# Fused group norm and attention on eight cores: the order of TensorE's passes over the last chunks of a weight product, with one split pass moved to GpSimd

**Trace summary.** The page is one execution under the profiler, slowest core; times in us unless marked ns, Lnnn a source line. Parts: engine busy times, 40 slices in busy tenths (PEclk is TensorE's granted clock), DMA queues, the critical chain, the costliest instruction groups (busy, mean ns, idle before and its releaser), DMA issues.

```text
span 303.7 us, 3352 instructions; the slowest of 8 cores (301.3 to 303.7 us)
## 1 busy us (share of the span) xinstructions
PE 291.8 (96%) x1265; PEld 239.7 (79%) x1265; DVE 215.3 (71%) x415; ACT 108.4 (36%) x159; POOL 2.3 (1%) x7
## 2 busy tenths in 40 slices
PE   6994999999999999999999999999999999999994
PEld 4773888888888888888888888888888888888882
DVE  2579877998589999997898422122899899972232
ACT  3352824212239634722800122222396256300000
POOL 0001000000000000001000000000000000000000
PEclk9997899999999999999999999999999999999999
DMA  6997504064000000003401710000000000033311
GB/s 172 311 339 212 176 7 132 2 197 148 0 2 1 1 0 2 0 0 118 151 11 42 191 46 0 0 2 0 0 0 2 0 1 3 0 125 122 101 69 69
DMA packets 9232, 20.93 MB, mean 69 GB/s; under 512 B 1024, under 2 KB 1280, under 8 KB 9216
## 3 DMA queue, kind: packets, MB, share of 16 engines
q1 hardware_dynamic: 9216, 20.72, 21.8%
HBM read 16.52 MB, written 4.19 MB: 68 GB/s over the span
## 4 chain that ended last, share of the span: by engine, by line
PE 89%; DMA 5%; DVE 3%; SPq 2%; issue 0%; DVEq 0%
PE bank L357 29%; PE bank L332 29%; PE bank L343 14%; PE bank L303 14%; DMA x_in<-x 5%; PE bank L267 3%; DVE stats L496 1%; SPq L153 1%; SPq L159 0%; SPq L156 0%; DVE at_lo L471 0%; DVE aux L720 0%; DVE aux L716 0%; DVE m_lo L471 0%; DVE mean_var L498 0%
## 5 line engine op out<-in xcount | busy, mean ns | idle before, releaser
L357 PE MATMUL bank<-at_hi,yz_hi 128*128 128x512 f32 x128 | 50.0, 390 | 0.0
L357 PE MATMUL bank<-at_lo,yz_hi 128*128 128x512 f32 x128 | 49.8, 389 | 0.0
L357 PE MATMUL bank<-at_hi,yz_lo 128*128 128x512 f32 x128 | 49.8, 389 | 0.0
L332 PE MATMUL bank<-xn_hi,yz_hi 128*128 128x512 f32 x128 | 49.8, 389 | 0.0
L332 PE MATMUL bank<-xn_lo,yz_hi 128*128 128x512 f32 x128 | 49.8, 389 | 0.0
L332 PE MATMUL bank<-xn_hi,yz_lo 128*128 128x512 f32 x128 | 49.8, 389 | 0.0
L411 ACT ACTIVATE score<-bank,r_col 128x512 f32<-128x512 f32 x32 | 21.7, 685 | 37.7 <-PE bank L332 25.9
L471 DVE TENSOR_TENSOR at_lo<-score,at_hi 128x512 fp32r<-128x512 f32 (+1 forms) x37 | 27.8, 755 | 8.0 <-ACT at_hi L370 8.0
L416 ACT ACTIVATE score<-score 128x512 f32<-128x512 f32 x32 | 20.0, 625 | 25.9 <-DVE score L691 25.9
L429 ACT ACTIVATE yz_hi<-bank,u_col 128x512 fp32r<-128x512 f32 x16 | 11.0, 690 | 49.6 <-PE bank L303 49.6
L668 DVE TENSOR_TENSOR bank<-score,bank 128x512 f32<-128x512 f32 x24 | 16.6, 691 | 16.3 <-ACT score L411 15.8
(11 more groups left out here) (84 smaller groups left out, 418.6 us busy)
## 6 DMA issues: line engine op xcount, KB each, us to landing
x_in<-x SPq DMA_DIRECT2D x8, 512.0 KB, 10.0
aux<-x SPq DMA_DIRECT2D x16, 256.0 KB, 3.8
out<-aux SPq DMA_DIRECT2D x15, 256.0 KB, 2.6
score<-w_qk SPq DMA_DIRECT2D x4, 512.0 KB, 7.6
aux<-w_vp SPq DMA_DIRECT2D x3, 512.0 KB, 13.7
score<-wq_t SPq DMA_DIRECT2D x1, 1024.0 KB, 12.7
score<-wk_t SPq DMA_DIRECT2D x1, 1024.0 KB, 5.8
score<-wp SPq DMA_DIRECT2D x1, 1024.0 KB, 6.0
```

Of the source, the lines that this page charges most:

```text
L332: last = pe.matmul(acc(first + S0 + n)[:, :], l, r, start=(k == 0 and m == 0), stop=(k == CT - 1 and m == 2))
L357: last = pe.matmul(acc(first + V0 + n)[:, :], l, r, start=(k == 0 and m == 0), stop=(k == NT - 1 and m == 2))
```

**Old kernel.**

| what | value |
|---|---|
| median of 3 runs | 305.42 us (305.29 to 347.14) |
| profiled execution | 305.48 us, span of its slowest core 303.7 us (cores 301.3 to 303.7) |
| TensorE busy | 291.8 us, 96% of the span |
| VectorE, ScalarE, GpSimd busy | 215.3 us (71%), 108.4 us (36%), 2.3 us (1%) |
| TensorE busy from 22.0 to 27.7 us | 1.10 us of 5.70, mean granted clock 0.84 |
| granted clock from 27.7 to 32.7 us | 0.50 |
| granted clock from 32.7 us to the end | 1.00 |

**Task.**

```python
xg = x.reshape(b, G, c // G, n)                    # 16 images, C = 512, n = 1024, G = 8
mean = xg.mean(axis=(2, 3), keepdims=True)
var = xg.var(axis=(2, 3), keepdims=True)
xn = ((xg - mean) * jax.lax.rsqrt(var + EPS)).reshape(b, c, n)
xn = xn * gamma[:, None] + beta[:, None]
q = jnp.einsum('oc,bcn->bon', wq, xn) + bq[:, None]
k = jnp.einsum('oc,bcn->bon', wk, xn) + bk[:, None]
v = jnp.einsum('oc,bcn->bon', wv, xn) + bv[:, None]
scale = 1.0 / c ** 0.5
attn = jax.nn.softmax(jnp.einsum('bci,bcj->bij', q, k) * scale, axis=-1)
out = jnp.einsum('bcj,bij->bci', v, attn)
out = jnp.einsum('oc,bcn->bon', wp, out) + bp[:, None]
return x + out.reshape(b, c, h, w)
```

**Modification.** N is no longer summed chunk by chunk. The order becomes: chunks 0 and 1 in full, the first group sum, the high pass of chunk 2, the second group sum, the high pass of chunk 3, the low passes of chunk 2, the low passes of chunk 3 bank by bank. The low part of chunk 1 is made by GpSimd, which waits for the high part alone; VectorE makes the other three. On VectorE the drains of M (m_in) move ahead: tile 1 to before the third channel's statistics, tile 2 to before the group mean, tile 3 to before the group variance. The load of wk_t waits for both makers of low parts.

```diff
--- before.py
+++ after.py
@@ -117,6 +117,7 @@
         vectors_ready = sem("vectors_ready")
         qk_hi_ready, qk_lo_ready = sem("qk_hi_ready"), sem("qk_lo_ready")
         vp_hi_ready, vp_lo_ready = sem("vp_hi_ready"), sem("vp_lo_ready")
+        vp_lo_by_pool = sem("vp_lo_by_pool")
         m_filled, m_hi_ready, m_drained = sem("m_filled"), sem("m_hi_ready"), sem("m_drained")
         n_filled, n_hi_ready, n_drained = sem("n_filled"), sem("n_hi_ready"), sem("n_drained")
         y_filled, y_hi_ready, y_drained = sem("y_filled"), sem("y_hi_ready"), sem("y_drained")
@@ -188,7 +189,8 @@
             sp.wait_ge(qk_lo_ready, CT)
             sp.dma_start(wq_t_in, whole(wq_t)).then_inc(wq_t_loaded, 16)
             sp.dma_start(bq_row, bias_rows[0, :].partition_broadcast(P)).then_inc(bias_rows_loaded[0], 16)
-            sp.wait_ge(vp_lo_ready, CT)
+            sp.wait_ge(vp_lo_ready, CT - 1)
+            sp.wait_ge(vp_lo_by_pool, 1)
             sp.dma_start(wk_t_in, whole(wk_t)).then_inc(wk_t_loaded, 16)
             sp.dma_start(bv_row, bias_rows[2, :].partition_broadcast(P)).then_inc(bias_rows_loaded[2], 16)
             sp.wait_ge(vectors_ready, U_DONE)
@@ -219,6 +221,9 @@
         def _(pool):
             pool.memset(half_neg[:, :], -0.5).then_inc(half_ready, 1)
             pool.wait_ge(half_ready, 1)
+            pool.wait_ge(vp_hi_ready, 2)
+            pool.tensor_tensor(parts_lo[:, VP + 1, :], vp_in[1], parts_hi[:, VP + 1, :].bitcast(f32),
+                               ALU.subtract).then_inc(vp_lo_by_pool, 1)
             for b in range(B):
                 pool.wait_ge(side_drained, 2 * b + 2)
                 pool.tensor_tensor(rstd[:, :], var_g[:, :], half_neg[:, :], ALU.pow).then_inc(rstd_ready, 1)
@@ -267,32 +272,49 @@
                 return pe.matmul(banks[t][:, :], l[:, first + k, tile(t)], r[:, first + k, H:2 * H],
                                  start=(k == 0 and m == 0), stop=(k == CT - 1 and m == 2))
 
-            def weight_chunk(banks, first, k, hi_ready, lo_ready, filled):
-                pe.wait_ge(hi_ready, k + 1)
-                if k < CT - 1:
-                    for m in range(3):
-                        if m == 1:
-                            if first == VP and k == 1:
-                                group_sum(0, 0)
-                                group_sum(0, 1)
-                            pe.wait_ge(lo_ready, k + 1)
-                        for t in range(CT):
-                            weight_step(banks, first, k, t, m)
-                else:
-                    pe.wait_ge(lo_ready, k + 1)
-                    for t in range(CT):
-                        for m in range(3):
-                            last = weight_step(banks, first, k, t, m)
-                        last.then_inc(filled, 1)
+            def weight_pass(banks, first, k, m):
+                for t in range(CT):
+                    weight_step(banks, first, k, t, m)
+
+            def last_chunk(banks, first, passes_left, filled):
+                for t in range(CT):
+                    for m in passes_left:
+                        last = weight_step(banks, first, CT - 1, t, m)
+                    last.then_inc(filled, 1)
 
             pe.wait_ge(warm_ready, 1)
             for n in range(WARM_UPS):
                 pe.matmul(n_banks[3][:, :], warm[:, 0:P], warm, start=True, stop=True)
             pe.wait_ge(mean_filled, P // GC)
-            for k in range(CT):
-                weight_chunk(m_banks, QK, k, qk_hi_ready, qk_lo_ready, m_filled)
-            for k in range(CT):
-                weight_chunk(n_banks, VP, k, vp_hi_ready, vp_lo_ready, n_filled)
+            for k in range(CT - 1):
+                pe.wait_ge(qk_hi_ready, k + 1)
+                weight_pass(m_banks, QK, k, 0)
+                pe.wait_ge(qk_lo_ready, k + 1)
+                weight_pass(m_banks, QK, k, 1)
+                weight_pass(m_banks, QK, k, 2)
+            pe.wait_ge(qk_lo_ready, CT)
+            last_chunk(m_banks, QK, (0, 1, 2), m_filled)
+
+            for k in range(2):
+                pe.wait_ge(vp_hi_ready, k + 1)
+                weight_pass(n_banks, VP, k, 0)
+                if k == 0:
+                    pe.wait_ge(vp_lo_ready, 1)
+                else:
+                    pe.wait_ge(vp_lo_by_pool, 1)
+                weight_pass(n_banks, VP, k, 1)
+                weight_pass(n_banks, VP, k, 2)
+            group_sum(0, 0)
+            pe.wait_ge(vp_hi_ready, 3)
+            weight_pass(n_banks, VP, 2, 0)
+            group_sum(0, 1)
+            pe.wait_ge(vp_hi_ready, 4)
+            weight_pass(n_banks, VP, 3, 0)
+            pe.wait_ge(vp_lo_ready, 2)
+            weight_pass(n_banks, VP, 2, 1)
+            weight_pass(n_banks, VP, 2, 2)
+            pe.wait_ge(vp_lo_ready, 3)
+            last_chunk(n_banks, VP, (1, 2), n_filled)
 
             def image(b, more):
                 first = JOBS * b
@@ -610,20 +632,19 @@
             channel_stats(0, 0)
             channel_stats(0, 1)
             m_in(0)
+            m_in(1)
             channel_stats(0, 2)
             channel_stats(0, 3)
             channel_means_out(0)
-            m_in(1)
+            m_in(2)
             group_mean_in(0)
-            vp_lo(1)
+            m_in(3)
             group_var_in(0)
-            m_in(2)
             vp_lo(2)
             scale_shift(0)
             dve.wait_ge(norm_step, NORM_STEPS)
             normalise(DVE_NORMALISES[0])
             vp_lo(3)
-            m_in(3)
             split_xn(0, 0)
             normalise(DVE_NORMALISES[1])
             for c in range(1, CT):
```

**Forecast.** TensorE, busy 96% of the span, was taken to bound the kernel from N on. N ending at 33.1 instead of 37.5 us gave minus 4.3; most of it was expected: 305.4 - 4.0 = 301.4 us, range 300.3 to 303.9.

**After the run.** The kernel now needs 0.85% less time.

The changed kernel takes 302.56 us, against 305.29 us before (medians). In some runs of every kernel the cores of a whole die show a lower granted clock for much of the time, and such runs, or such cores of a profile, are left out throughout. The ratio, which isn't the quotient of the two medians, is 0.9915, with a 95% interval of 0.9891 to 0.9939: a gain of 0.85%, that is 2.6 us, between 1.9 and 3.3. The profiled execution took 302.57 us; its slowest core, core 3, spans 300.8 us.

A forecast was written before the change was run, and what follows sets the result against it.

The forecast's parts named there:

- time won at Y's start is won at the end: From N on TensorE bounds the kernel, so time won at N's end stays won unless a later wait eats it.
- subtracting one end of N from the other: On TensorE, N would end at 33.1 us instead of 37.5: minus 4.3 us.
- the last sixteen matmuls: At N's end, short idle stretches may lower the clock; these would cost twice as much and about 2 us of gain remain.
- forty matmuls: Before, forty of N's matmuls were still to do behind TensorE's idle stretch, the first twelve at a granted clock of 0.50.
- the last low part of N at 31.3 us: VectorE's low part of chunk 3, which ended at 31.94 us, would end some 0.6 us earlier.
- the end of N at 33.1: Only eight matmuls, 1.8 us, would follow the last low part, so N ends at 33.1 us instead of 37.5.
- The first low part of xn: Y needs it; ready at 33.66 us before, it would come over half a microsecond sooner as a drain of M moves.
- the pass end by 23.3 us: GpSimd's low pass, startable at 20.2 us, has 3.1 us to leave the first group sum alone, two and a half times VectorE's duration.
- The strongest way to slower: GpSimd pass over 6 us, then eight half-clock matmuls: first sum 5 us later, N's end beyond 39, time 307.5 us; slower 0.02.

**Why the prediction was right on the way and too high on the size.**

The forecast was 301.4 us, a gain of 4.0; measured were 302.56 us, a gain of 2.6 (1.9 to 3.3). The time lies in its range, the forecast gain above the interval.

**The main cause.** Before, 32 of N's matmuls stood behind a wait for a low part: TensorE did only two small sums from 22.1 to 27.75 us, the first twelve of the 32 then ran at a granted clock of 0.50 (1.2 of 2.4 GHz) on the slowest core, and all of them took 9.7 us. After, TensorE has done 24 of them when the last low part of N is ready, waits 1.4 us for it and has eight left. Y starts 7.27 us behind the second group sum instead of 10.66, in the mean of the cores, and the clock is 1.00 throughout N.

In the old order the larger part of this was the clock's. With filler matmuls put into the idle stretches of the kernel before and nothing moved, the kernel took 303.76 us, 1.9 us less than before by the ratio. On the six cores where the fillers kept the clock up, Y started 8.54 us behind the second group sum, so of the 3.4 us won there 2.1 are the clock's and 1.3 the order's; on the two where it fell all the same, Y started 10.1 and 10.0 us behind. The Trainium skill says in "TensorE: Matmul & The Clock Gate", section "What's actually happening", that "the default state is throttled, and activity releases the throttle". The traces agree: the same 32 matmuls took 9.7 us behind an idle TensorE and 7.4 us behind a busy one.

The new order wins the 3.4 us even where the clock falls. With the low part of chunk 1 given back to VectorE and the new order kept, the clock was at 0.50 from 27 to 29 us on two of eight cores, TensorE still waited for the last low part (0.38 and 0.42 us), and Y started 7.27 us behind the second group sum on these two as on the others. So 2.1 and 1.3 are shares of what the old order cost; the new order takes TensorE's pace off the path ahead of the last low part. That kernel took 303.38 us: the rest of the gain, 0.8 us between the medians, came with GpSimd's pass.

The way back agrees, but doesn't separate the two. With the first group sum put back ahead of chunk 1's low passes in the changed kernel, an idle stretch of 2.6 us came back, the granted clock fell to 0.50, and the kernel took 305.09 us, in one run; but the second sum also stood behind twelve matmuls then, instead of four. The moves of M's drains on VectorE were not tried apart from the new order.

**Right: time won at Y's start is won at the end.** The prediction held that nothing later would eat the gain. The span less Y's start is 266.2 us in both kernels, and ScalarE's wait for the bias of the scores grew from 6.8 to 7.3 us without holding TensorE.

**Right in the result, not named as a source: the clock.** The prediction had the half clock in its account of before. It put the gain down to the order, by subtracting one end of N from the other, and the sum contained the clock's 2.1 us without saying so, which was luck more than foresight. It also feared that short idle stretches might keep the half clock over the last sixteen matmuls and leave 2 us of the gain. On the two cores that lost the clock in the new order, the loss lay ahead of the last low part and cost nothing; no run shows it over the last eight.

**Wrong by count, without effect.** The prediction said that forty matmuls were left behind the idle stretch; there are 32. The sum used only the eight that follow the last low part, and those took 1.94 us from the first one's start to Y's (32.65 to 34.59), near to the 1.8 of the forecast.

**Wrong: the last low part of N at 31.3 us, and the end of N at 33.1.** The prediction had the last low part end 0.6 us earlier than in the kernel before. On the slowest core it ended at 32.60, 0.7 us later, and Y started at 34.59. The first low part of xn, also expected sooner, ended at 33.88 instead of 33.66 but still ahead of Y. Three things are shown:

- The first group sum. The prediction saw that GpSimd's pass and chunk 1's low passes now stand ahead of it, and asked that the pass end by 23.3 us, from a start at 20.2. The pass was no slower than that allowed, 2.39 us against 3.1. But on the slowest core it started at 21.55, as M's matmuls had ended late, and the group sum came at 25.94, 1.8 us behind its input at 24.16. In the mean of the cores 0.7 us were lost between the last statistics and the second group sum. The chain had moved: on the slowest core before it ran through the arrival of x, on the slowest core now through M's last matmul, ScalarE's high parts and GpSimd.
- GpSimd's reciprocal root, which the prediction took over at 1.01 us, took 1.92, and VectorE waited 0.98 us for it. With one drain of M moved to run beside it in place of a subtraction, it took 1.01 again, Y started 0.5 us earlier behind the second group sum, and the kernel took 301.96 us. The two terms, 0.7 and 0.5 us, make up most of the 1.4 us by which the gain fell short.
- The clock at the head of M. The change leaves this stretch as it was, and the half clock there differs between the cores of one execution. On two of the eight cores of the changed kernel, the slowest among them, M's first eight matmuls took 3.3 and 3.6 us, against 2.2 to 2.6 on the others. Those cores started Y at 34.4 and 34.6 us, the other six at 32.5 to 33.7; among the six is one that began M as late, at 7.15 us, and started Y at 33.4. The profile before has no core with 3.3 us there (2.1 to 2.8), so it isn't shown what such a loss would have cost in the old order. With five more warm-up matmuls the half clock was gone from M's head on all cores, but the time, 302.12 us, didn't stand clear of the changed kernel's: two cores were late by the load of a weight tile. So it is shown that this stretch sits on the slowest cores' chain, not how much the kernel would gain without it.

**The strongest way to slower** needed a GpSimd pass of over 6 us and a fallen clock. Neither came. What a late group sum costs did show in the kernel with the first group sum moved ahead: its second sum started at 29.82 us on one core, and Y 7.3 us behind it, as in the changed kernel.

**What to carry to other kernels.**

An idle stretch of TensorE can be paid twice, once as a wait and once as the half clock behind it; ask of each reordering whether it fills such a stretch, and price the clock apart from the order, by rows at both levels. Where TensorE waits again further on, half pace ahead of that wait may cost nothing, as on the two cores above. A small product that leads the critical chain of another engine must not stand behind matmuls that wait for a slower producer: compare the time at which its input is ready with the time at which it runs, on every core, as the slowest one may have another chain. When a pass is moved to GpSimd, look at what VectorE runs beside each of GpSimd's operations, the small ones too.

**What the runs showed of the hardware.**

- GpSimd's reciprocal root of 128x4 elements takes 1.01 us, but 1.92 when VectorE has begun a subtraction with both inputs in SBUF (the memory on the core that holds the tiles) 0.16 us before it; it then ends 0.87 us behind that subtraction's end. It is slow with a big GpSimd pass ahead of it, with a scratch root ahead of it, and (1.85 us) with nothing ahead of it, and 1.01 us when VectorE's neighbour reads a bank of TensorE's results, even if a subtraction from SBUF begins 0.4 us later. The Trainium skill says in "SBUF — State Buffer", section "Who interferes with whom", that a VectorE tensor_tensor with both inputs in SBUF contends with GpSimd's reads. The traces agree where the subtraction began first: it kept its 1.21 us, and the root took 0.91 us longer. Where the root began 0.43 us ahead of the subtraction, both kept their pace (1.01 and 1.22 us).
- VectorE can be held too. A cast of 128x4 elements takes it 0.17 us; on the slowest core of the changed kernel, beside GpSimd's subtraction (21.55 to 23.94 us), the one that leads to the first group sum took 0.59 us and ended at 23.96, with that pass:

```profile
23.37 0.59 DVE L523 CAST sum_hi<-mean_var 128x4 fp32r<-128x4 f32 x1
```

- GpSimd's subtraction of 128x1024 took 2.39 us, VectorE's 1.22. The ratio of 1.96 is the one that the Trainium skill gives in "GPSIMD Engine Reference", section 3.1, for an addition of 2048 elements.
- The clock behind an idle stretch isn't the same on all cores of one execution. With 1.2 to 1.5 us between the warm-ups and M, cores 1 and 3 of the changed kernel ran the head of M at half pace and core 5 at full pace. With the fillers in place, two of eight cores still lost the clock at 26 us, and so did two of eight, at 26.2 and 26.9 us, with the new order and the low part given back to VectorE.
